# First attention: the sums' reciprocals in two buffers, their store and their spread in different steps, and four loads moved

**Trace summary.** The page is one execution under the profiler, slowest core; times in us unless marked ns, Lnnn a source line. Parts: engine busy times, 40 slices in busy tenths (PEclk is TensorE's granted clock), DMA queues, the critical chain, the costliest instruction groups (busy, mean ns, idle before and its releaser), DMA issues. The chain is left out here.

```text
span 860.1 us, 16253 instructions; the slowest of 8 cores (843.4 to 860.1 us)
## 1 busy us (share of the span) xinstructions
PE 784.2 (91%) x4819; PEld 377.8 (44%) x4819; DVE 471.5 (55%) x797; ACT 459.1 (53%) x998; POOL 165.0 (19%) x233
## 2 busy tenths in 40 slices
PE   6989999999989989889998998988799998998998
PEld 2434323232233534457555556632222222244898
DVE  3258787876851255663554464249878884015211
ACT  4436787768778424445345353342478787741221
POOL 5430200201134032330220230130100101104100
PEclk9979999999999999999999999999899999897999
DMA  6898300101024356000000000099001624007000
GB/s 151 142 183 123 48 2 2 27 2 28 1 57 88 111 154 184 1 1 1 2 1 1 1 1 2 0 148 150 1 1 2 192 69 160 15 1 220 2 2 13
DMA packets 55024, 49.19 MB, mean 57 GB/s; under 512 B 22313, under 2 KB 46014, under 8 KB 54942
## 3 DMA queue, kind: packets, MB, share of 16 engines
q1 hardware_dynamic: 54942, 48.16, 25.7%
HBM read 40.48 MB, written 6.05 MB: 54 GB/s over the span
## 5 line engine op out<-in xcount | busy, mean ns | idle before, releaser
L906 DVE TENSOR_REDUCE first_mx<-first_ps 128x2 f32<-128x1024 f32 (+4 forms) x136 | 144.3, 1096 | 44.0 <-PE first_ps L985 26.2
L877 ACT ACTIVATE first_prob<-first_ps 128x512 f32<-128x512 f32 (+4 forms) x272 | 135.2, 565 | 31.7 <-PE first_ps L1013 21.5
L906 DVE TENSOR_REDUCE last_mx<-last_ps 128x2 f32<-128x1024 f32 (+1 forms) x104 | 117.1, 1178 | 22.0 <-PE last_ps L985 21.6
L877 ACT ACTIVATE last_prob<-last_ps 128x512 f32<-128x512 f32 (+1 forms) x208 | 111.6, 598 | 28.8 <-PE last_ps L1013 27.9
L1013 PE MATMUL last_ps<-last_late_qpack,last_late_kpack 112*128 112x512 bf16 (+1 forms) x208 | 68.4, 403 | 3.5 <-ACT last_prob L877 2.2
L1013 PE MATMUL first_ps<-first_cross_qpack,first_cross_kpack 112*128 112x512 bf16 (+1 forms) x208 | 63.3, 383 | 2.4 <-ACT first_prob L877 1.1
L1028 PE MATMUL last_ps<-last_prob,all_late_vals 128*17 128x512 f32 (+3 forms) x536 | 60.8, 527 | 0.5 <-ACT last_work L861 0.5
L1028 PE MATMUL first_ps<-first_prob,first_cross_vals 128*17 128x512 f32 (+2 forms) x424 | 55.1, 590 | 0.3
L1013 PEld LDWEIGHTS last_ps<-last_late_qpack,last_late_kpack 112*128 112x128 bf16 (+1 forms) x208 | 17.0, 99 | 72.9 <-issue 71.1
L1973 PE MATMUL local_ps<-local_hnT,local_w 128*128 128x256 f32 (+1 forms) x192 | 46.1, 391 | 1.7 <-DVE local_hnT L1805 1.1
L1633 ACT ACTIVATE local_prob<-local_ps,local_nmx 128x256 f32<-128x256 f32 (+1 forms) x64 | 28.0, 446 | 34.5 <-DVE local_nmx L1707 34.3
(11 more groups left out here) (337 smaller groups left out, 1283.7 us busy)
## 6 DMA issues: line engine op xcount, KB each, us to landing
tail_w<-in_L_ffn_W SPq DMA_DIRECT2D x8, 1024.0 KB, 9.1
first_cross_kpack<-cross_kspill SPq DMA_DIRECT2D x24, 200.1 KB, 6.2
last_late_kpack<-late_kspill SPq DMA_DIRECT2D x24, 200.1 KB, 7.5
moe_w<-in_L_ffn_W SPq DMA_DIRECT2D x8, 512.0 KB, 8.6
local_w<-in_L_ffn_w SPq DMA_DIRECT2D x2, 1364.0 KB
late_kspill<-first_beside_parts SPq DMA_DIRECT2D x6, 300.8 KB, 5.3
first_work<-first_den_spill SPq DMA_DIRECT2D x28, 64.0 KB, 2.0
first_cross_qpack<-cross_qspill SPq DMA_DIRECT2D x24, 64.0 KB, 4.4
```

The source lines that it names most:

```text
L877: nc.scalar.activation(prob[0:rows, i % PROBS, q0:T], ps[0:rows, SCORE_BANK + i % S2_RING, q0:T], ACT.Exp, scale=SCALE).then_inc(exp_done, 1)
L906: nc.vector.tensor_reduce(out, src, AX_X, ALU.max).then_inc(jobs.taken["dve"], 1)
```

**Starting point.**

| | before |
|---|---|
| median time of 2 runs | 860.95 us (859.99 to 861.91) |
| the profiled execution's own time | 861.78 us |
| its span, core 6, the slowest | 860.1 us |
| spans of the eight cores | 843.4 to 860.1 us |
| mean granted TensorE clock, core 6 | 0.967 |
| PE busy | 784.2 us (91%) |
| DVE busy | 471.5 us (55%) |
| ACT busy | 459.1 us (53%) |
| POOL busy | 165.0 us (19%) |

**Computes.**

```python
y = jnp.einsum('bhqk,bhkd->bhqd', jax.nn.softmax(att, axis=-1), v)        # causal, 512 keys
y = y + jnp.einsum('bhqk,bhkd->bhqd', jax.nn.softmax(attc, axis=-1), vc)  # context, 1601 keys
y = y.transpose(0, 2, 1, 3).reshape(x.shape[0], T, C)
return y @ Wp + bp
x = x + _L0_xattn_ref(_layernorm(x), ctx_512, ...)     # the attention of the change
x = x + _L0_ffn_ref(_layernorm(x), ...)                # the local layers, next
x = x + _L1_xattn_ref(_layernorm(x), ctx_512, ctx_512, ...)   # its keys and values: the "late" ones
x = x + _L1_ffn_ref(_layernorm(x), ...)
```

**Modification.**

`den` becomes two buffers, taken in turn, with a semaphore for the arrivals of each; a group's copy of sums waits for the store of the group two before it. The store stays at the step of the reciprocal, and the spreading reads stand two steps later (steps 20, 23, 37, 40, 54, 58 and 61 instead of 18, 21, 35, 38, 52, 56 and 59). The four 512 KB loads, all at step 62 before, stand at steps 58, 59, 60 and 61. The 15 jobs of the late keys and values take the steps 52 to 66, one each, instead of 53 to 66.

```diff
--- before.py
+++ after.py
@@ -53,7 +53,7 @@
 OWN_BANKS = [0, 1, 2, 3]
 DEN_BANK, SPREAD_BANKS = 5, [4, 6, 7, 5]
 LAG = 2
-LAST_LOOK, HAND_ON = 53, 7
+LAST_LOOK, HAND_ON = 52, 3
 PROBS = 11
 LEAD_SCORES = 3
 WEIGH_HALF = T // 2
@@ -626,7 +626,7 @@
 
     prob, y, rden, sums_of = store["prob"], store["y"], store["rden"], [store["sums"][:, i] for i in range(SUMS)]
     sums = sums_of[(NGR - 1) % SUMS]
-    den = ph.sb("den", [P, HG * T // P])
+    den = ph.sb("den", [P, 2, HG * T // P])
     den_by_q = ph.sb("den_by_q", [P, NT, HG])
     den_spill = nc.dram_tensor(f"{name}_den_spill", [NGR, HG, T], F32).ap()
     mx = ph.sb("mx", [P, MAXES, HG * NT, max(len(it.lchunks) for it in attentions)])
@@ -634,8 +634,9 @@
     m3 = ph.sb("m3", [P, MAXES, HG * NT, 32], BF16)
     largest_done, max_split = ph.sem("largest_done"), ph.sem("max_split")
     s2_mm, exp_done, av_mm = ph.sem("s2_mm"), ph.sem("exp_done"), ph.sem("av_mm")
-    sums_out, den_in, inverted, den_out, spread, shared, normed = (
-        ph.sem(s) for s in ("sums_out", "den_in", "inverted", "den_out", "spread", "shared", "normed"))
+    den_in = [ph.sem(f"den_in{i}") for i in range(2)]
+    sums_out, inverted, den_out, spread, shared, normed = (
+        ph.sem(s) for s in ("sums_out", "inverted", "den_out", "spread", "shared", "normed"))
     biased, own_mm, m3_zero, spread_mm = (ph.sem(s) for s in ("biased", "own_mm", "m3_zero", "spread_mm"))
     last_sums, den_mm, den_inv, scaled, y_biased, y_last = (
         ph.sem(s) for s in ("last_sums", "den_mm", "den_inv", "scaled", "y_biased", "y_last"))
@@ -725,14 +726,19 @@
             def turn_sums(n):
 
                 sp.wait_ge(sums_out, n + 1)
+                if n > 1:
+                    sp.wait_ge(den_out, 16 * (n - 1))
                 for h in range(HG):
-                    sp.dma_start(den[32 * h:32 * h + 32, :], sums_of[n % SUMS][32 * h + D:32 * h + D + 1, :]
-                                 .rearrange("p (a b) -> p a b", b=HG * T // P)).then_inc(den_in, 16)
+                    sp.dma_start(den[32 * h:32 * h + 32, n % 2, :], sums_of[n % SUMS][32 * h + D:32 * h + D + 1, :]
+                                 .rearrange("p (a b) -> p a b", b=HG * T // P)).then_inc(den_in[n % 2], 16)
+
+            def store_sums(n):
+
+                sp.wait_ge(inverted, n + 1)
+                sp.dma_start(den_spill[n].rearrange("h (a b) -> (h a) b", b=HG * T // P), den[:, n % 2, :]).then_inc(den_out, 16)
 
             def spread_sums(n):
 
-                sp.wait_ge(inverted, n + 1)
-                sp.dma_start(den_spill[n].rearrange("h (a b) -> (h a) b", b=HG * T // P), den[:]).then_inc(den_out, 16)
                 sp.wait_ge(den_out, 16 * (n + 1))
                 if n:
                     sp.wait_ge(normed, n)
@@ -760,9 +766,10 @@
                             pack(sp, beside[b]["attention"], "k", c, rows)
                 if s == NT:
                     setup["loads"](sp)
-                if "handed_on" in setup and s == HAND_ON + first_step[1 + max(n for n in range(NGR) if groups[n][0] is setup["handed_on"][0])]:
-                    sp.wait_ge(s2_mm, HG * (s - HAND_ON))
-                    for dst, src, done in setup["handed_on"][1]:
+                if "handed_on" in setup:
+                    free = first_step[1 + max(n for n in range(NGR) if groups[n][0] is setup["handed_on"][0])]
+                    for dst, src, done in setup["handed_on"][1][max(0, s - free - HAND_ON):max(0, s - free - HAND_ON + 1)]:
+                        sp.wait_ge(s2_mm, HG * free)
                         sp.dma_start(dst, src).then_inc(done, 16)
                 if s > NT and s % 3 == 0 and setup["prefetch"]:
                     dst, src, done = setup["prefetch"].pop(0)
@@ -775,6 +782,8 @@
                     if sums_step(n) == s and n < NGR - 1:
                         turn_sums(n)
                     if n < NGR - 1 and s == invert_step(n):
+                        store_sums(n)
+                    if n < NGR - 1 and s == invert_step(n) + 2:
                         spread_sums(n)
             for u in range(max(0, len(units) - SPLIT_RING), len(units)):
                 sp.wait_ge(*split.spilled_by(u))
@@ -860,7 +869,7 @@
                     act.wait_ge(normed, n - SUMS + 1)
                 nc.scalar.activation(sums_of[n % SUMS], ps[:, AV_BANK, :], ACT.Copy).then_inc(sums_out, 1)
 
-            nc.scalar.activation(den[:, 0:1], k["half"][:, 0:1], ACT.Exp)
+            nc.scalar.activation(den[:, 0, 0:1], k["half"][:, 0:1], ACT.Exp)
             for job, who in opening:
                 if job[0] != "look":
                     take(job)
@@ -915,8 +924,8 @@
                 copy_largest(nc.vector.tensor_copy, n, 1).then_inc(odd_copied, 1)
 
             def invert(n):
-                dve.wait_ge(den_in, 16 * HG * (n + 1))
-                nc.vector.reciprocal(den[:], den[:]).then_inc(inverted, 1)
+                dve.wait_ge(den_in[n % 2], 16 * HG * (n // 2 + 1))
+                nc.vector.reciprocal(den[:, n % 2], den[:, n % 2]).then_inc(inverted, 1)
 
             for job, who in opening:
                 if job[0] == "look":
```

**Effect.** Change in run time: +1.2%.

The changed kernel takes 872.31 us (median of 11 runs, 864.75 to 876.05), and the kernel before, run beside it, 862.31 us. The ratio is 1.0124 (95% interval 1.0086 to 1.0163): 1.2% slower, where 859.3 us was forecast.

What follows compares the result with a forecast made beforehand. TensorE was taken as the bound where the change acts. Gains of 1.26 us (group 6's late copy) and 0.3 us (late jobs), about 1.6 us off 860.95 us, gave 859.3 us, range 856.5 to 862.5.

Steps and rivals of the forecast that it cites:

- What bounds the stage: From 235 to 292 us TensorE is the bound, busy 53.15 us at clock 1.00; at most 3.9 us can be won.
- SyncE's own waits for stores: In SyncE's queue, three waits of 7.3 us in all vanish behind two steps of other work; hardly any on TensorE's path.
- The late copy of group 6's sums: Issued at 267.21 behind group 5's store and spread, it makes TensorE idle 1.26 us, which two buffers should remove.
- One late job per step: One late job per step, instead of two at the first, may win back some of TensorE's idle time, estimated at 0.3 us.
- The loads were free: Four loads ahead of group 6's spread win nothing; the projection needs its product late enough that 5.1 us of delay are free.
- A way to the other side: Loads hold the last spread back 8 us, GpSimd hands key parts on late: 3 us lost, 1.3 not won, 864 us.

**Why the prediction was wrong.**

The forecast was a gain of 1.6 us; the kernel lost 1.2% instead, about 10 us on the slowest core, and the first attention (from ScalarE's first exponential to its table load for the local layers) grew by 6.5 us. The main cause is the two steps between each store of reciprocals and the reads that spread them. With nothing but this put into the kernel before, the time was 1.0119 times that of before (1.0024 to 1.0215), and the first attention took 212.1 us, against 211.8 with the whole change and 205.3 before. With the spreads back at their stores, and the late keys back at step 53 too, it took 206.2 us.

**What bounds the stage: right.** TensorE was the bound, and what counted was only what ended as a wait of TensorE.

**SyncE's own waits for stores would vanish behind two steps of other work, at no price: this is the step that failed.** The waits for stores did fall, from 7.3 to 1.9 us. But the forecast took "two steps later" for a place in time, and it is a place in a queue. In these steps SyncE also stores late key parts (some 300 KB for each chunk of the late keys), and waits for GpSimd to make them; its waits for them rose from 11.0 to 28.7 us on the slowest core. The forecast followed the spread backwards, to SyncE's wait that it hides, and not forwards, to who needs it: GpSimd's product, which frees one of two buffers of sums, which ScalarE needs to empty the bank in which TensorE goes on. Before, there was no wait in that chain, so no row named it; between GpSimd's product and ScalarE's copy it had 0.6 us of slack. With the spread of the fifth group (group 4) issued at 257.62 (core 4 after) instead of 247.47 (core 6 before), 10.1 us later in the mean of the cores, GpSimd waited 5.50 us, ScalarE 4.84 and TensorE 5.06, and TensorE 4.8 to 7.5 us on the eight cores.

**The late copy of group 6's sums cost 1.26 us, and two buffers would free it: the wait went, but not by that.** The wait of TensorE behind that copy, for VectorE's remainder of the last key chunk, 0.3 to 1.5 us on the eight cores before, was on none of them after the change. It was also on none of them with the late spreads alone, where there is still one buffer; and with two buffers and the spreads and late keys back in their steps it was there on six cores, 0.7 to 2.5 us. So the two buffers alone do not remove it: the copy stands behind group 5's spread as well as its store. What removes it when the spreads are late was not isolated. That it went in the changed kernel is luck for the forecast.

**One late job per step would win 0.3 us: no run shows that gain, and a loss was measured in its place.** With all spreads at their stores, starting the late keys at step 52 and not 53 made the first attention about 1.5 us longer (208.1 against 206.6 us, cores 0 to 3), and TensorE waited 1.3 to 2.1 us there for the copy of the sums where it had not waited. The first late key part then stands in the queue ahead of a store of reciprocals.

**The loads were free while they delayed the last product by no more than 5.1 us: too much was counted as free.** The last spread was issued at 289.0 us in the mean of the cores instead of 276.2, and the projection waited for its product, 0.7 to 3.2 us on five cores. With the loads put back where they were that spread was issued no earlier (290.4), but of the wait 0.3 us on one core was left.

**A way to the other side was named, and sized too small.** The forecast put it at 3 us, by two megabytes of loads ahead of the last spread and by GpSimd kept waiting by late spreads. With the loads put back, the first attention still took 211.9 us. The loads were the wrong half of that sentence, and GpSimd's waiting the right one, at twice the price; it reached TensorE through the sums' buffer, which the forecast did not name.

**The clock adds to the wait.** On core 6 TensorE waited 6.2 us, to 263.75, and its granted clock fell during the wait and stayed at 0.50 into the stretch from 268 to 270. These are two-microsecond stretches of that core:

```profile
258.00:260.00 2.00, 0.00 (x0) 0.00 (x0) 0.00 (x0) 0.00 (x0) 0.00 (x0) 0.83 1.04 205
260.00:262.00 2.00, 0.00 (x0) 0.00 (x0) 0.00 (x0) 0.00 (x0) 0.35 (x1) 0.50 0.01 4
262.00:264.00 2.00, 0.26 (x4) 0.18 (x8) 0.00 (x0) 1.00 (x3) 1.85 (x3) 0.50 0.00 0
264.00:266.00 2.00, 2.00 (x10) 0.33 (x3) 0.64 (x1) 1.55 (x4) 1.23 (x3) 0.50 0.15 51
266.00:268.00 2.00, 2.00 (x5) 0.78 (x4) 0.00 (x0) 0.91 (x2) 0.60 (x1) 0.50 0.34 120
268.00:270.00 2.00, 2.00 (x10) 0.15 (x8) 0.64 (x1) 1.74 (x4) 0.64 (x2) 0.61 0.49 142
```

The columns are the stretch, its length, busy time of TensorE, its weight load, VectorE, ScalarE and GpSimd, the granted clock, and DMA share and rate. From 264 to 270 the engine is busy for 6 us at 0.50, 0.50 and 0.61, that is 1.2 GHz where it had 2.4: 2 x (0.50 + 0.50 + 0.39) = 2.8 us more than at full clock. The eight matmuls that weigh the values took 1.91 us right behind the wait and 1.05 us at 271.74. So on this core a wait of 6.2 us took 9.0 us of TensorE's time, by this estimate; the first attention grew by 6.8 us there (205.5 to 212.3), so not all of it shows in the length. The Trainium skill, "TensorE: Matmul & The Clock Gate", section "What's actually happening", states that the idle array runs at 1.2 GHz and the busy one at 2.4; by that rule, the trace agrees, with 0.50 behind the wait and 1.00 from 270 on.

**A shorter path for one link did not help, which a reading of the chain alone would have missed.** With a third place for the sums, TensorE's wait for ScalarE's copy was gone on all eight cores, yet the kernel was 1.0178 times the time before (1.0070 to 1.0285) and the projection waited 6.0 to 7.2 us for GpSimd's last product. With the spread of the fifth group alone put back, the wait shrank to 1.4 to 3.7 us and the kernel was still 1.0057 times before (1.0010 to 1.0105). The loss went only when the spreads, all of them, and the late keys were both back in their steps.

The wait for the store cannot simply be dropped to have both. The Trainium skill, "DMA: Bandwidth & Descriptors", section "Two DMAs through the same engine are not ordered", states that a DMA that reads what an earlier one wrote must be issued behind a wait for the earlier one's semaphore. No run here shows it, since every kernel kept that wait.

What stays open: in the two profiled executions the mean of the spans rose by 9.8 us, 6.5 of it in the first attention, 1.2 in the opening and 2.0 in the stages behind, where the program is the same. Over the runs the mean of the eight cores' times rose by 5.6 us only, so the 3.2 us outside the stage may be no more than the spread between executions. And the shares of the late spreads and the late keys do not add up: the spreads alone lengthen the first attention by 6.8 us, the late keys' step by about 1.5 with the spreads put back, and the whole change by 6.5.

**What to carry to other kernels.**

A transfer moved "two steps later" in an in-order queue is moved behind every wait that stands in those steps. Before moving it, list those waits, and follow the transfer forwards to the buffer that it frees; a chain with slack has no row in the profile of before, so count its slack from the timeline. Where the engine that reads the transfer also makes what the queue waits for, keep the transfer ahead of those waits, or the two hold each other up. And put each part of a change into the kernel before by itself: the wait that two buffers were meant to remove was gone without them (late spreads, one buffer) and there with them (two buffers, spreads at their stores).

**What the runs showed of the hardware.**

The reads that spread the reciprocals, 64 KB each, took 2.1 us from issue to landing before (median of 12 in 244 to 300 us, core 6; 2.0 to 2.3 on the eight cores) and 3.4 us after (core 4; 3.4 to 5.2). After, they stand right behind stores of about 300 KB and loads of 512 KB; with the late spreads alone and the loads behind them the medians were 2.8 to 5.2 us. And a wait of 6.2 us of TensorE cost nearly half as much again in clock, 2.8 us on core 6, an estimate from the granted clock of three stretches.
